# Placing the preceding group's transposes and convolution steps between the output heads

**Profiler page.** The page is one execution under the profiler, slowest core; times in us unless marked ns, Lnnn a source line. Parts: engine busy times, 40 slices in busy tenths (PEclk is TensorE's granted clock), DMA queues, the critical chain, the costliest instruction groups (busy, mean ns, idle before and its releaser), DMA issues.

```text
span 449.5 us, 7990 instructions; the slowest of 8 cores (441.2 to 449.5 us)
## 1 busy us (share of the span) xinstructions
PE 380.4 (85%) x3258; PEld 262.9 (58%) x3258; DVE 227.8 (51%) x501; ACT 147.3 (33%) x416; POOL 46.4 (10%) x84
## 2 busy tenths in 40 slices
PE   1987895999899959999979879667969987997597
PEld 1873673676676827767657567364824743854154
DVE  2589945817739138175373392956082154071212
ACT  1266742116133131152321422226082063062022
POOL 7017000000000000000000003500220020023000
PEclk9995997799999986999969999959897999998779
DMA  8999999999999999999999999999999999999800
GB/s 184 320 333 337 311 334 321 333 321 324 329 337 319 328 319 344 328 324 324 342 328 312 331 336 331 314 337 331 337 325 332 327 326 331 336 320 311 256 28 24
DMA packets 35781, 138.07 MB, mean 307 GB/s; under 512 B 4048, under 2 KB 4736, under 8 KB 35232
## 3 DMA queue, kind: packets, MB, share of 16 engines
q1 hardware_dynamic: 35408, 136.85, 93.5%
q0 software_dynamic: 272, 0.69, 0.4%
q10 hardware_dynamic: 64, 0.02, 0.0%
HBM read 136.49 MB, written 1.05 MB: 306 GB/s over the span
## 4 chain that ended last, share of the span: by engine, by line
PE 43%; DMA 33%; DVE 20%; ACT 2%; issue 1%; SPq 0%; DVEq 0%; ACTq 0%
DMA ring<-in_w_k 17%; PE pb L681 16%; DMA out_ring<-in_wout_w 14%; PE pb L891 7%; DVE acc L1378 5%; PE pb L741 5%; PE pb L908 3%; PE pb L933 2%; DMA x_sb<-in_x 2%; PE pb L732 2%; PE pb L666 1%; DVE xc L1291 1%; DVE ring_lo L1328 1%; DVE xc L1274 1%; DVE out_p_lo L1402 1%
## 5 line engine op out<-in xcount | busy, mean ns | idle before, releaser
L741 PE MATMUL pb<-ring,xs 128*32 128x256 f32 x1024 | 68.2, 400 | 0.0
L908 PE MATMUL pb<-out_ring,wfT 128*32 128x320 f32 x512 | 46.6, 472 | 18.3 <-DMA out_ring<-in_wout_w 18.3
L1378 DVE SCALAR_TENSOR_TENSOR acc<-vT,consts,acc 128x528 f32<-128x528 f32 (+1 forms) x64 | 56.6, 884 | 1.7
L681 PE MATMUL pb<-fl_hi,w_hi 128*128 128x512 f32 (+1 forms) x176 | 44.6, 398 | 3.5 <-DVE o_sb L1395 2.3
L741 PEld LDWEIGHTS pb<-ring,xs 128*32 128x32 f32 x1024 | 29.7, 113 | 23.6 <-issue 8.8
L681 PE MATMUL pb<-fl_hi,ring_lo 128*128 128x512 f32 (+1 forms) x192 | 42.8, 365 | 0.0
L1366 DVE TENSOR_REDUCE st<-pb 80x4 f32<-80x512 f32 x8 | 5.5, 686 | 72.2 <-PE pb L712 72.2
L681 PEld LDWEIGHTS pb<-fl_hi,w_hi 128*128 128x128 f32 x176 | 31.7, 200 | 17.2 <-issue 7.4
L1328 DVE TENSOR_TENSOR ring_lo<-ring,w_hi 128x1024 fp32r<-128x1024 f32 x22 | 26.7, 1222 | 28.1 <-ACT w_hi L1027 28.1
L681 PE MATMUL pb<-fl_lo,w_hi 128*128 128x512 f32 (+1 forms) x176 | 39.1, 364 | 1.5 <-DVE fl_lo L1351 1.5
L681 PEld LDWEIGHTS pb<-fl_hi,ring_lo 128*128 128x128 f32 x192 | 34.2, 190 | 5.3
(11 more groups left out here) (211 smaller groups left out, 577.6 us busy)
## 6 DMA issues: line engine op xcount, KB each, us to landing
ring<-in_wv_w SPq DMA_DIRECT2D x128, 512.0 KB, 18.4
out_ring<-in_wout_w SPq DMA_DIRECT2D x63, 640.0 KB, 22.1
ring<-in_wqk_w SPq DMA_DIRECT2D x16, 512.0 KB, 19.0
ring<-in_w_k SPq DMA_DIRECT2D x8, 512.0 KB, 17.3
ring<-in_w_q SPq DMA_DIRECT2D x8, 512.0 KB, 17.2
ring<-in_w_v SPq DMA_DIRECT2D x8, 512.0 KB, 16.3
out_p<-in_wout_p SPq DMA_DIRECT2D x4, 1024.0 KB, 16.3
x_sb<-in_x SPq DMA_DIRECT2D x4, 512.0 KB, 8.6
```

Source lines behind the costliest of these rows:

```text
L681: ins = mm(o, w[:, f * D:f * D + D], t[:, f, :].rearrange("p (g t) -> p g t", t=GT)[:, :, tok], start=k == 0 and f == 0, stop=k == 2 and f ...
L741: ins = mm(banks[B_WV][WT * j:WT * j + WT, 0:256], xs[:, q % (2 * PER_HEAD), :], w[:, 256 * j:256 * j + 256], start=q == 0, stop=q == WVW - 1)
L908: ins = mm(banks[B_OW[i % 2]][WT * j:WT * j + WT, 0:OCOLS], wfT[:, (h % 2) * 4 + h // 2, :], w[:, OCOLS * j:OCOLS * j + OCOLS], start=h == ...
L1378: done(v.scalar_tensor_tensor(out=fo, in0=fi, scalar=consts[:, DWP + t:DWP + t + 1], in1=fo, op0=ALU.mult, op1=ALU.add))
```

**Old kernel.**

| | before |
|---|---|
| median of 3 runs | 452.08 us (450.45 to 453.71) |
| profiled execution, its own time | 451.26 us |
| its span on the slowest core (core 4) | 449.5 us |
| spans of the 8 cores | 441.2 to 449.5 us |
| TensorE matmul busy, core 4 | 380.4 us (85%) |
| VectorE busy | 227.8 us (51%) |
| ScalarE busy | 147.3 us (33%) |
| head matmuls (L908), busy and idle before them | 46.6 us, 18.3 us (waiting for `out_ring` loads) |
| read from HBM | 136.49 MB |

**Computes.**

```python
wf = jnp.einsum('...hnv,...hvd->...hnd', nds, wv)
wf = wf + _dwconv(wv, conv_w_w, conv_w_b, WN)
wf = _merge(wf) @ Wout_w                       # Wout_w: (8 * 128, 32 * 32 * 16)
wfeat = wfeat + wf                             # wfeat: the patch features, scaled
out = wfeat.reshape(b, WN, WN, WS, WS, C).transpose(0, 5, 1, 3, 2, 4).reshape(b, C, SZ, SZ)
x = out + x
...
out = _conv2d_same(x, w1, b1)
out = jax.nn.relu(out)
out = _conv2d_same(out, w2, b2)
return out + x
```

**Patch.** The transposes stand behind head 0 of the next group, and the convolutions are cut into steps, one behind each head: own rows behind head 1, halo rows behind head 2, the rows beside behind head 3, the second convolution's own rows behind head 4 and its halo rows behind head 5. In the last group each of them stands one head sooner, the transposes ahead of head 0. The second convolution of a group now runs in the next group everywhere. The matmuls themselves are the same.

```diff
-CONV2_AT, TRANSPOSE_AT, CONV1_AT = 0, 1, 4
-LATE_CONV2_AT = 6
...
-            def conv1(i):
-
-
-                part = conv1_part(i)
-                at = whole(part)
-                n = at[3]
-                o = banks[B_C1][:, 0:2 * n * RB].rearrange("p (h k) -> p h k", h=2)
+            def conv1_bank(i):
+                return banks[B_C1][:, 0:2 * conv1_part(i)[2] * RB].rearrange("p (h k) -> p h k", h=2)
+
+            def conv1_own_rows(i):
+
+                if i == 0:
+                    pe.wait_ge(s_tmain, 1)
+                    pe.wait_ge(s_tside, 1)
+                    pe.wait_ge(s_cpad, 1)
                 pe.wait_ge(s_ya, i + 1)
                 if i > 0:
                     pe.wait_ge(s_z, i)
                 for k in range(3):
-                    mm(o, toep[:, 0, k, :], flat(columns(y_sb, *at, k - 1)), start=k == 0, stop=False)
+                    mm(conv1_bank(i), toep[:, 0, k, :], flat(columns(y_sb, *whole(conv1_part(i)), k - 1)), start=k == 0, stop=False)
+
+            def conv1_halo_rows(i):
+
                 pe.wait_ge(s_hyv, i + 1)
                 for k, shift in ((3, -1), (4, 1)):
-                    ins = mm(o, toep[:, 0, k, :], flat(columns(halo_y, *at, shift)), start=False, stop=k == 4)
+                    ins = mm(conv1_bank(i), toep[:, 0, k, :], flat(columns(halo_y, *whole(conv1_part(i)), shift)), start=False, stop=k == 4)
                 ins.then_inc(s_c1, 1)
+
+            def conv1_beside(i):
+
+                at = whole(conv1_part(i))
+                n = at[3]
...
-            def conv2(i):
+            def conv2_bank(i):
+                return banks[B_C2][:, 0:2 * conv2_part(i)[2] * RB].rearrange("p (h k) -> p h k", h=2)
+
+            def conv2_own_rows(i):
 
                 pe.wait_ge(s_z, i + 1)
                 if i >= 2:
                     pe.wait_ge(s_fin, finished(i - 1))
-                at = whole(conv2_part(i))
-                o = banks[B_C2][:, 0:2 * at[3] * RB].rearrange("p (h k) -> p h k", h=2)
                 for kw in range(3):
-                    mm(o, toep[:, 1, kw, :], flat(columns(z_sb, *at, kw - 1)), start=kw == 0, stop=False)
+                    mm(conv2_bank(i), toep[:, 1, kw, :], flat(columns(z_sb, *whole(conv2_part(i)), kw - 1)), start=kw == 0, stop=False)
+
+            def conv2_halo_rows(i):
+
                 pe.wait_ge(s_hzv, i + 1)
-                mm(o, toep[0:96, 1, 3, :], flat(columns(halo_z, *at, 0, slice(0, 96))), start=False, stop=True).then_inc(s_c2, 1)
+                mm(conv2_bank(i), toep[0:96, 1, 3, :], flat(columns(halo_z, *whole(conv2_part(i)), 0, slice(0, 96))),
+                   start=False, stop=True).then_inc(s_c2, 1)
 
...
+                sooner = 1 if i == GROUPS - 1 else 0
+                if sooner:
+                    window_out_transpose(i - 1)
                 for h in range(H):
                     window_out_head(i, h)
-
-                    if 2 < i < GROUPS - 1 and h == CONV2_AT:
-                        conv2(i - 2)
-                    if i > 0 and h == TRANSPOSE_AT:
+                    if i == 0:
+                        continue
+                    if h + sooner == 0:
                         window_out_transpose(i - 1)
-                    if i > 0 and h == CONV1_AT:
-                        if i == 1:
-                            pe.wait_ge(s_tmain, 1)
-                            pe.wait_ge(s_tside, 1)
-                            pe.wait_ge(s_cpad, 1)
-                        conv1(i - 1)
-                    if i >= GROUPS - 2 and h == LATE_CONV2_AT:
-                        conv2(i - 1)
+                    if h + sooner == 1:
+                        conv1_own_rows(i - 1)
+                    if h + sooner == 2:
+                        conv1_halo_rows(i - 1)
+                    if h + sooner == 3:
+                        conv1_beside(i - 1)
+                    if h + sooner == 4 and i > 1:
+                        conv2_own_rows(i - 1)
+                    if h + sooner == 5 and i > 1:
+                        conv2_halo_rows(i - 1)
             window_out_transpose(GROUPS - 1)
-            conv1(GROUPS - 1)
+            conv1_own_rows(GROUPS - 1)
+            conv1_halo_rows(GROUPS - 1)
+            conv1_beside(GROUPS - 1)
             last_conv2()
```

**Effect.** Change in run time: -0.87%.

The changed kernel takes 448.21 us (median of 6, 446.84 to 448.65) against 451.81 us for the kernel before (median of 6, 450.06 to 453.71): 3.6 us less. The ratio of the two is given as 0.9913 with a 95% interval of 0.9884 to 0.9943, so 0.9% faster; it is not quite the quotient of the two medians (0.992), here and in the experiments. In two later sets of runs, on other chips, the same kernel stood at 0.9898 (0.9861 to 0.9935) and 0.9943 (0.9917 to 0.9970).

A forecast was written before the change was run, and what follows sets the result against it. The prediction took loads to bound the output stage, so only work behind the last landing counted: -2.8 us for head 7 and +1.3 us for the clock gave -1.5 us, 450.6 us, range 448.0 to 453.3.

The forecast's parts named there:

- loads bound the groups ahead: Output stage: the DMA engines are busy for a share of 1.01 from 412 to 420 us, TensorE idle before heads.
- spreading the steps over groups 1 to 6: Groups 1 to 6 of the output stage: moves TensorE work inside the wait for loads, given nothing.
- the distance from the landing of the last load to head 7: Last group, slowest core: head 7 can start at the landing, 433.3 instead of 436.07 us, 2.8 us off the path.
- the 1.3 us set against the gain: End from head 7 on: without dense work ahead it may start at 1.2 GHz; estimate between 0 (warm) and 4.2 (cold).
- its strongest way to a slower kernel: Own rows' and halo steps behind head 7: clock stays low through both, +4.2 - 2.8 = +1.4 us, 453.5 us.

**Why the prediction was wrong.**

The measured ratio is 0.9913 (0.9884 to 0.9943), 3.6 us faster. The main cause: in the kernel before, the first and second convolution of group 6 stood between head 4 and head 7 of the last group. When the last load had landed, the first was just ending, and heads 5 and 6, the second convolution and head 7 still had to run, so head 7 ended 4.3 us behind that landing (mean of eight cores). In the changed kernel it ends 1.0 us behind it, and the kernel behind head 7 keeps its 12.7 us on the cores whose clock is not held down. That is 3.3 us; the rest lies within the interval. With the new places in group 7 alone the kernel took 0.9933 of the time before; with the new places in groups 1 to 6 alone, 0.9982, no measurable difference.

- That loads bound the groups ahead, and that spreading the steps over groups 1 to 6 is worth nothing, was right: the DMA share was 0.97 to 1.01 from 412 to 420 us on the cores read of both kernels, and that part alone stood at 0.9982.
- That the gain is the distance from the landing of the last load to head 7 was right in kind and too small in size. The prediction took 2.8 us from one core, the slowest. That core had the shortest distance of the eight; over all of them head 7 started 2.8 to 4.3 us behind the landing, mean 3.5 us. The term measures 3.3 us. The prediction also called 2.8 us a bound of the gain, while its range reached down to 4.1 us faster.
- The step that failed most is the 1.3 us set against the gain for a low granted clock behind head 7. The prediction took the 0.58 that the clock had from 420 to 430 us on one core of the kernel before, reasoned that the end would lack dense work ahead of it, and let the low clock reach past head 7. But the moved convolutions are dense work too, and they now fill the waits: on core 1 of the changed kernel TensorE was busy for 9.66 of the 10 us from 420 us at a clock of 0.95. Behind head 7 the clock was 0.95 to 1.00 on cores 0 to 3, as in the kernel before, and the own rows and halo rows of the last group's first convolution took the same 2.20 and 1.45 us. The term was 0 on most cores.
- The case that the prediction gave as its strongest way to a slower kernel, a clock that stays low behind head 7, at up to 4.2 us, does occur on single cores. On two of 48 cores (six profiled executions with the new places in group 7 and all matmuls) the clock stayed at 1.2 GHz there and the end took 16.0 and 16.1 us, 3.3 us more; in one of these executions that core set the time of the whole chip. The three measurements of the changed kernel, 0.9898, 0.9913 and 0.9943, may differ for this reason; that is not shown, as the clock of this stretch is known for the profiled executions only.
- The forecast of -1.5 us thus came from two terms mis-sized in the same direction: 0.5 us too little gain and about 1.3 us too much cost. Its range reached down to 448.0 us and held the 448.21 us, but its upper end, 453.3 us, lay below the 453.5 us of its own case for a slower kernel.
- With most of group 6's convolution matmuls left out and all waits kept, the kernel stood at 0.9943, the same as the changed kernel beside it, so a cost of leaving them out is not shown in the time. It shows in the clock: up to the end of head 7 it was 0.75 or less on 11 of 24 cores, against 6 of 48 with all matmuls. Few of these cores pay. On one of the 11 the clock was 0.50 to the end of head 7 and 1.00 behind it. What decides whether it comes back in time stays open.

On the two cores with the longest end the granted clock was 0.50 to 0.51 around the sparse end of the loads, and 0.94 once own rows, halo rows and the rows beside had followed one another. The Trainium skill, page "TensorE: Matmul & The Clock Gate", section "What's actually happening", says that the throttled state is the default and that activity releases the throttle; these two cores agree in direction.

**What to carry to other kernels.**

When an in-order engine ends a stage that waits for loads, compare the last load's landing with the start of the work that needs it, on every core: work that stands between in program order and could have run during the waits is worth the part of it that runs behind the landing (3.3 us here), while the same reordering ahead of that point was worth nothing measurable here, and neither was cutting it fine. Take the distance from all cores, as the slowest one can be the least typical: 2.8 us there against a mean of 3.5. A low clock that is seen among waits is a risk for the dense work behind them, not a sure cost: here a clock that stayed halved cost 3.3 us behind the last wait for a load on two of 48 cores, and on four others that had it ahead of that point it came back in time.

**What the runs showed of the hardware.**

In the first profiled execution of the changed kernel all four cores of one die had a granted clock of 0.81 from 330 to 390 us, while the cores of the other die ran at 1.00 (one at 0.89 for 15 us). Core 7, then core 0, from 345 to 360 us:

```profile
345.00:360.00 15.00, 15.00 (x101) 10.65 (x100) 2.73 (x13) 1.72 (x8) 0.00 (x0) 0.81 1.01 334
...
345.00:360.00 15.00, 14.10 (x138) 9.87 (x137) 6.85 (x34) 6.97 (x32) 0.53 (x1) 1.00 0.99 331
```

Despite that clock the last head of core 7 ended 0.9 us behind the landing of its last load, as loads bound that die too; only the end behind it grew, from 12.8 to 14.0 us. The Trainium skill, page "TensorE: Matmul & The Clock Gate", section "Seeing it yourself", tells of a peak-current limiter that takes a whole die to 13/16 of its clock when three or more of its cores run dense matmuls; 13/16 is 0.8125, and the 0.81 here agrees. The extent does not always: core 0 above was busy for 14.10 of the 15 us at 1.00, and in the profiled execution of the changed kernel with the places of groups 1 to 6 in group 7 too, from 345 to 360 us, cores 6 and 7 had 0.81 and cores 4 and 5 of the same die 1.00. So a part of a die can be held back alone.

The other surprise is how little the state of the clock before a short wait says of the state behind it: 0.50 then 1.00 on one core of the kernel with most of group 6's convolution matmuls left out, against 0.66 in the last 2.9 us of head 7 and then 0.51 for 8.4 us on one core of the changed kernel.
